# Linear attention in two halves of heads, and expert rows made already transposed and centred

### What is the reference?

```python
def _phi(x): return softplus(x) + 1e-6
x = x + cross_attention(layernorm(x), ctx)          # 16 heads of 64, 257 keys
# causal linear attention, 16 heads of 16, T = 32
q, k, v = heads(xn @ Wq.T), heads(xn @ Wk.T), heads(xn @ Wv.T)   # xn = layernorm(x)
qf, kf = _phi(q), _phi(k)
num[t] = qf[t] . sum_{s<=t} kf[s] (x) v[s];  den[t] = qf[t] . sum_{s<=t} kf[s] + 1e-6
x = x + (num / den) @ Wo.T
# 8 experts of 352, top 2, scale 2.5, and 2 shared; router logits from layernorm(x)
x = x + ffn(layernorm(x))
```

### What was edited?

- q and k features are made per half of the heads (et), q and k of a half side by side in one bank; softplus is max(x, log(1 + exp(min(x, 40))) + 1e-6).
- Scores are products of 32 partitions (two heads) by 64 columns; the query features are kept in two copies, even heads and odd heads (parity), in place of the eight copies of each half.
- Wo is centred over its outputs once (lwo_c) and the residual's rows are centred on GpSimd; products with these put the centred rows of the third layernorm, transposed, straight into PSUM. The untransposed rows are still made, after them, for the moments and the residual.
- Small values of root and router are moved to PSUM; the pieces of chunks 3 to 9 are made high at other places; chunk 6 is loaded after pv_made instead of o_made; fewer keep_warm.

```diff
-HIGH_AFTER = {1: ((5, 1), (5, 2)), 2: ((6, 0), (6, 1)), ...}
+HIGH_AFTER = {1: ((6, 0),), 2: ((6, 1), (6, 2)), 3: ((7, 0), (7, 1)), ...}
-WARM = {"start": 9, "norm": 8, "features": 7, "mask": 1, "halves": 1, "divide": 3, "copy": 2, "center": 4}
+WARM = {"start": 9, "norm": 8, "features": 3, "mask": 1, "divide": 2, "copy": 1, "center": 1}
...
+        root_steps = [ps[:, bank, 480:482] for bank in (1, O_BANK, Y_BANK)]
+        rl = ps[:, LOG_BANK, 2 * E:6 * E].rearrange("p (i e) -> p i e", e=E)
+        rsm = ps[:, LOG_BANK, 8 * E:9 * E]
 # SyncE, before chunk 6
-                    sp.wait_ge(o_made, 1)
+                    sp.wait_ge(pv_made, KC)
 # GpSimd, after low(0..2)
-            (qx of its heads)
+            pool.wait_ge(rows_kept, 1)
+            pool.wait_ge(xT_made, 2 * KC)
+            nc.gpsimd.tensor_tensor(xn[:], x2[:], mv[:, 1, 0:1].broadcast_to([P, D]), ALU.subtract
+                                    ).then_inc(x2_centred, 1)
 # ScalarE
+            high(3, 0)
             guess(1)
+            high(3, 1)
             copy_rowsT(1)
-            (feature_abs, feature_exp, feature_log for 0 and 1; qx of its heads)
+            for et in range(KC):
+                rest = ps[:, LIN_BANK[et], 2 * P:4 * P]
+                act.wait_ge(capped, et + 1)
+                nc.scalar.activation(rest, rest, ACT.Exp).then_inc(soft_exp, 1)
+                act.wait_ge(soft_exp, et + 1)
+                nc.scalar.activation(soft[:, et, :], rest, ACT.Ln, bias=1.0).then_inc(soft_log, 1)
             ...
+            for j in range(2):
+                nc.scalar.activation(qp[:, 1, j, :], ps[:, LIN_BANK[1], 2 * P:3 * P], ACT.Identity,
+                                     scale=parity[:, j:j + 1]).then_inc(qp_ready["scalar"], 1)
+            high(3, 2)
             for i in range(2):
                 high(4, i)
             act.wait_ge(oT_made, 1)
             copy(oT[:, 0, :], ps[:, OT_BANK[0], 0:P]).then_inc(oT_ready["scalar"], 1)
+            for kc in range(KC):
+                act.wait_ge(yT_made, kc + 1)
+                copy(x3_h[:, kc, :], ps[:, ROWS_BANK[2][kc], 0:P]).then_inc(x3_high, 1)
+            guess(2)
             high(4, 2)
-            high(5, 0)
-            guess(2)
-            (x3_h, after transposed rows)
             ...
             silu(0)
+            high(5, 0)
             silu(1)
+            high(5, 1)
+            high(5, 2)
 # VectorE
+            dve.wait_ge(ld["lw"], 16)
+            st.link(V.tensor_reduce(lwo_mean[:, :, 0], lw[:, 3], AX.X, ALU.add))
+            st.link(V.tensor_scalar(lwo_mean[:, :, 1], lwo_mean[:, :, 0], 1.0 / D, None, ALU.mult))
+            V.tensor_tensor(lwo_c[:], lw[:, 3], lwo_mean[:, :, 1:2].broadcast_to([P, KC, D]), ALU.subtract
+                            ).then_inc(lwo_centred, 1)
             dve.wait_ge(ld["bv"], 16)
             ...
+            def cap(et):
+                dve.wait_ge(lin_made, et + 1)
+                V.tensor_scalar(ps[:, LIN_BANK[et], 2 * P:4 * P], ps[:, LIN_BANK[et], 0:2 * P], SOFT_CAP, None, ALU.min
+                                ).then_inc(capped, 1)
+            def features(et):
+                dve.wait_ge(soft_log, et + 1)
+                z = ps[:, LIN_BANK[et], 0:2 * P]
+                V.scalar_tensor_tensor(kf[:, et, :], soft[:, et, P:2 * P], EPS, z[:, P:2 * P],
+                                       ALU.add, ALU.max).then_inc(kf_ready, 1)
+                V.scalar_tensor_tensor(ps[:, LIN_BANK[et], 2 * P:3 * P], soft[:, et, 0:P], EPS, z[:, 0:P],
+                                       ALU.add, ALU.max).then_inc(q_soft, 1)
+            cap(0)
+            cap(1)
+            features(0)
+            ...
+            V.tensor_tensor(qp[:, 0], ps[:, LIN_BANK[0], None, 2 * P:3 * P].broadcast_to([P, 2, P]),
+                            parity[:, :, None].broadcast_to([P, 2, P]), ALU.mult).then_inc(qp_ready["vector"], 1)
+            features(1)
+            masked(0)
+            masked(1)
             ...
-            dve.wait_ge(y_made, 1)
-            moments(2, ps[:, Y_BANK, 0:D])
-            for w in halves():
-                V.tensor_scalar(xn[:, w], ps[:, Y_BANK, w], mv[:, 2, 0:1], None, ALU.subtract).then_inc(xn_ready, 1)
-            half_variance(2)
             (x3_l)
+            dve.wait_ge(y_made, 1)
+            moments(2, ps[:, Y_BANK, 0:D])
+            half_variance(2)
             inverse_root(2)
             ...
-                st.add(V.scalar_tensor_tensor(rsm[:, 3:4], top8[:, 0, 0:1], top8[:, 0, 1:2], rsm[:, 2:3],
+                st.add(V.tensor_scalar(rsm[:, 3:4], top8[:, 0, 0:1], top8[:, 0, 1:2], tiny[:],
                                               ALU.add, ALU.add))
 # TensorE
+            def linear_scores(et):
                 for b in range(NB):
                     w = slice(T * b, T * b + T)
-                    ins = mm(ps[w, SC_BANK[et], 0:D], feat[:, 1, et, w], qx[et][:, :, w], start=True, stop=True)
+                    for r in range(P // T):
+                        rows = slice(T * r, T * r + T)
+                        ins = mm(ps[w, SC_BANK + r, 2 * T * et:2 * T * et + 2 * T], kf[rows, et, w],
+                                 qp[rows, et, :, w], start=True, stop=True)
             ...
+            linear_scores(0)
+            mm(ps[:, Y_BANK, 0:D], ident[:], x2[:], start=True, stop=False)
+            keep_warm(WARM["mask"], 4)
+            (wait for kf, qp of half 1 and am of half 0)
+            linear_scores(1)
+            numerators(0)
+            numerators(1)
+            keep_warm(WARM["divide"], 1)
             transpose_rows(OT_BANK, o, o_ready, 0, oT_made)
+            pe.wait_ge(x2_centred, 1)
+            for dt in range(KC):
+                w = slice(dt * P, (dt + 1) * P)
+                mm(ps[:, ROWS_BANK[2][dt], 0:P], xn[:, w], ident[:], start=True, stop=False)
+            keep_warm(WARM["copy"], 1)
+            pe.wait_ge(lwo_centred, 1)
             for kc, who in enumerate(("scalar", "vector")):
                 pe.wait_ge(oT_ready[who], 1)
+                for dt in range(KC):
+                    ins = mm(ps[:, ROWS_BANK[2][dt], 0:P], lwo_c[:, kc, dt * P:(dt + 1) * P], oT[:, kc, :],
+                             start=False, stop=kc == KC - 1)
+                    if kc == KC - 1:
+                        ins.then_inc(yT_made, 1)
+            for kc in range(KC):
                 ins = mm(ps[:, Y_BANK, 0:D], oT[:, kc, :], lw[:, 3, kc, :], start=False, stop=kc == KC - 1)
             ins.then_inc(y_made, 1)
-            keep_warm(WARM["center"], 6)
-            transpose_rows(ROWS_BANK[2], xn, xn_ready, 2 * KC, xT_made)
+            keep_warm(WARM["center"], 1)
```

More of the change, by code:

```diff
@@ L146, in build @@
         of_head = sb("of_head", [P, LH // KC])
+        parity = sb("parity", [P, 2])
         zero = sb("zero", [P, 1])
@@ L158, in build @@
         lw = sb("lw", [P, 4, KC, D])
+        lwo_c = sb("lwo_c", [P, KC, D])
+        lwo_mean = sb("lwo_mean", [P, KC, 2])
         x = sb("x", [P, D])
@@ L169, in build @@
         mv = sb("mv", [P, 3, 2])
-        lnt = sb("lnt", [P, 3, 4])
+        lnt = sb("lnt", [P, 3, 2])
         qb_heads = sb("qb_heads", [P, P])
@@ L181, in build @@
         den = sb("den", [P, KC, 2, LH // KC])
-        rl = sb("rl", [P, 4, E])
-        rsm = sb("rsm", [P, 8])
+        top_logit = sb("top_logit", [P, 1])
+        rsum_e = sb("rsum_e", [P, 1])
+        route_by = sb("route_by", [P, 1])
+        tiny = sb("tiny", [P, 1])
+        others = sb("others", [P, E])
         top8 = sb("top8", [P, 2, E])
@@ L198, in build @@
         place["at"] = PROBS
[L199 to L202, removed]
+        soft = sb("soft", [P, KC, 2 * P])
+        kf = sb("kf", [P, KC, P])
+        qp = sb("qp", [P, KC, 2, P])
         am = sb("am", [P, KC, LH // KC, T])
@@ L250, in build @@
         ATT_BANK = ((4, 5), (6, 7))
-        O_BANK, LIN_BANK, V_BANK = 1, (6, 3), 7
-        SC_BANK, PV_BANK, Y_BANK = (0, 2), (1, 4), 3
+        O_BANK, LIN_BANK, V_BANK = 1, (6, 7), 5
+        SC_BANK, PV_BANK, Y_BANK = 0, (4, 5), 6
         ROWS_BANK = ((0, 3), (2, 5), (4, 5))
-        OT_BANK, LOG_BANK, DOWN_BANK = (5, 0), 7, 6
+        OT_BANK, LOG_BANK, DOWN_BANK = (7, 0), 7, 6
         def f32(ap):
@@ L306, in build @@
         v_made = sem("values_made")
[L307 to L310, removed]
+        capped = sem("features_capped")
+        soft_exp = sem("feature_exponentials_ready")
+        soft_log = sem("feature_logarithms_ready")
+        parity_ready = sem("parity_ready")
         v_ready = sem("values_ready")
-        feat_ready = sem("features_ready")
-        qx_ready = {e: sem(f"head_queries_ready_by_{e}") for e in QX_BY}
+        q_soft = sem("query_features_ready")
+        kf_ready = sem("key_features_ready")
+        qp_ready = {e: sem(f"parity_queries_ready_by_{e}") for e in ("vector", "scalar")}
         sc_made = sem("linear_scores_made")
@@ L319, in build @@
```

(109 more changed lines are left out.)

37 lines of the change are left out of this document (10 added, 27 removed).

### Where does the old version spend its time?

The page is one execution under the profiler, slowest core; times in us unless marked ns, Lnnn a source line. Parts: engine busy times, 40 slices in busy tenths (PEclk is TensorE's granted clock), DMA queues, the critical chain, the costliest instruction groups (busy, mean ns, idle before and its releaser), DMA issues.

```text
span 112.3 us, 2433 instructions; the slowest of 8 cores (109.8 to 112.3 us)
## 1 busy us (share of the span) xinstructions
PE 103.0 (92%) x940; PEld 92.3 (82%) x940; DVE 58.0 (52%) x161; ACT 61.1 (54%) x139; POOL 77.4 (69%) x75
## 2 busy tenths in 40 slices
PE   4939999979999999999997978989999999999990
PEld 4919998758889898887995956969989999999990
DVE  0430048799868959640317395368972344313431
ACT  4100029353739677997602599464559668664520
POOL 5300019899999495789994079999507999999900
PEclk9999999999999999999999999999999999999999
DMA  3799997999899617400799999700003910000001
GB/s 54 55 254 401 190 293 178 315 367 349 275 332 352 258 49 253 173 0 0 259 292 278 299 286 381 311 7 6 0 0 105 347 61 0 6 0 0 0 0 47
DMA packets 5564, 19.18 MB, mean 171 GB/s; under 512 B 1073, under 2 KB 2866, under 8 KB 4018
## 3 DMA queue, kind: packets, MB, share of 16 engines
q1 hardware_dynamic: 5410, 19.03, 54.0%
q10 hardware_dynamic: 144, 0.00, 0.1%
HBM read 18.90 MB, written 0.13 MB: 170 GB/s over the span
## 4 chain that ended last, share of the span: by engine, by line
PE 71%; DVE 16%; DMA 6%; issue 2%; ACT 2%; SPq 0%
PE ps L954 7%; DMA wq<-in_wqT 6%; PE ps L956 6%; PE ps L955 6%; PE ps L979 6%; PE ps L1024 4%; PE ps L1234 4%; PE ps L1229 4%; PE ps L1228 4%; PE ps L1070 4%; PE ps L993 3%; PE ps L1139 3%; PE ps L1084 3%; PE ps L1244 3%; PE ps L1027 2%; PE ps L1152 2%
## 5 line engine op out<-in xcount | busy, mean ns | idle before, releaser
L493 POOL TENSOR_TENSOR fw_l<-fw_raw,fw_h 128x768 fp32r<-128x768 f32 (+2 forms) x30 | 50.2, 1717 | 7.5 <-ACT fw_h L521 7.5
L521 ACT ACTIVATE fw_h<-fw_raw 128x768 fp32r<-128x768 f32 (+2 forms) x30 | 21.9, 791 | 0.0
L928 DVE TENSOR_TENSOR hT_l<-ps,hT_h 128x384 fp32r<-128x384 f32 (+1 forms) x10 | 5.3, 530 | 16.2 <-ACT hT_h L521 16.1
L1228 PE MATMUL ps<-fw_h,x_h 128*128 128x384 f32 (+1 forms) x38 | 13.3, 351 | 0.2 <-ACT x_h L521 0.2
L962 PE MATMUL ps<-ident 128*128 128x128 f32 x70 | 11.4, 318 | 1.6 <-POOL ident L435 1.6
L1229 PE MATMUL ps<-fw_l,x_h 128*128 128x384 f32 (+1 forms) x38 | 12.6, 333 | 0.0
L962 PEld LDWEIGHTS ps<-ident 128*128 128x128 f32 x70 | 10.6, 228 | 2.2 <-POOL ident L435 1.6
L559 ACT ACTIVATE ps<-ps,mx 128x257 f32<-128x257 f32 x16 | 7.1, 447 | 5.8 <-DVE mx L768 3.7
L657 ACT ACTIVATE sg<-ps,lnt 128x384 f32<-128x384 f32 (+1 forms) x10 | 5.4, 555 | 7.9 <-PE ps L1234 6.1
L1234 PE MATMUL ps<-fw_h,x_l 128*128 128x384 f32 (+1 forms) x38 | 9.7, 336 | 0.0
L453 POOL COPY bkd<-bk_sb 64x8 f32<-64x8 f32 x2 | 0.4, 194 | 12.2 <-DMA bk_sb<-in_bk 12.2
(11 more groups left out here) (149 smaller groups left out, 246.8 us busy)
## 6 DMA issues: line engine op xcount, KB each, us to landing
fw_raw<-in_ffn SPq DMA_DIRECT2D x9, 1152.0 KB, 12.5
ct<-in_ctxT SPq DMA_DIRECT2D x4, 258.0 KB, 12.1
wq<-in_wqT SPq DMA_DIRECT2D x2, 512.0 KB, 7.6
wk<-in_wk SPq DMA_DIRECT2D x2, 512.0 KB, 10.0
cn<-in_ctx SPq DMA_DIRECT2D x4, 256.0 KB, 10.3
wv<-in_wvT SPq DMA_DIRECT2D x1, 1024.0 KB, 15.0
wo<-in_woT SPq DMA_DIRECT2D x1, 1024.0 KB, 15.2
lw<-in_lwT SPq DMA_DIRECT2D x1, 1024.0 KB, 17.2
```

The lines of the kernel that those rows point to most:

```text
L493: nc.gpsimd.tensor_tensor(fw_l[s][:, w], fw_raw[s][:, w], f32(fw_h[s][:, w]), ALU.subtract).then_inc(fw_low, 1)
L521: return nc.scalar.activation(dst, src, ACT.Identity)
L1228: mm(dst, x3_h[:, kc, :], weights(fw_h, kc), start=kc == 0, stop=False)
```

### How fast was the old version?

| | |
|---|---|
| time before, median of 3 | 114.14 us (113.42 to 114.23) |
| the profiled execution's own time | 114.13 us |
| its span on the slowest core | 112.3 us (cores 109.8 to 112.3) |
| granted TensorE clock | 1.0 on seven cores, 0.997 on one |
| PE, PEld busy | 103.0 us (92%), 92.3 us (82%) |
| DVE, ACT, POOL busy | 58.0 (52%), 61.1 (54%), 77.4 us (69%) |

### Did it help?

Change in run time: +2.6%.

The changed kernel took 117.25 us (median of 5, 116.45 to 122.79) against 113.91 us of the kernel before. It is slower by 2.6 per cent, ratio 1.026 with a 95% interval of 1.021 to 1.032. That ratio takes the three executions in which neither half of the chip was slowed (median 116.92 us); in the experiments' rounds cores 0 to 3 had a lower granted clock in nearly every execution of every kernel, so there the medians of all executions are compared. The forecast was 110.8 us.

The account below looks back on a forecast made before the run. TensorE was taken as the limit, waiting on a serial VectorE and ScalarE chain up to the experts' first product, then nearly full. Gains of 2.7 + 0.6, about 3.3 us, gave 110.8 us, range 109.2 to 112.9.

Parts of the forecast that it names:

- the overlap inside the linear attention: Linear attention in two halves, the second trailing by one engine's work: output rows transposed near 69.5 instead of 71.78, 2.3 us.
- The scores start on time: Linear attention: features of the first half of the heads let scores start 3.7 us after the projections begin.
- The one-column sum: Routing: the 1.81 us sum becomes an op into PSUM of about 0.2 us.
- The wait that was to go: Experts: hidden rows come near 77.9, before TensorE asks, so its 0.6 us wait goes.
- the 3.3 forecast: Total gain forecast for the kernel, about 3.3 us: 2.7 + 0.6.
- the sum's two terms: Experts' first product starting near 72.5 instead of 75.2, 2.7 us, and TensorE's wait on the hidden rows going, 0.6 us.
- The named way to no gain: Second layernorm's guess behind chunk 3's split: chunk 3 lands near 62 us rather than 58, time about 114.5 us.

### Why was the prediction wrong?

**The main cause.** TensorE ran out of loaded code, and on most cores its clock halved behind the stop. Its instructions come in blocks of 16 KB, 256 instructions, nearly all of them loads or products. In the changed kernel one block holds hardly anything but the linear attention's numerators, 256 records that are issued in 1.5 us, and the next block can be used only 3.4 to 5.1 us after they begin. So every core stops behind them for 1.4 to 3.2 us with no semaphore to wait for, and goes on 1.3 to 1.5 us after a 16 KB packet of code has landed. On 7 of 8 cores the granted clock then fell to 1.2 GHz.

Of the two, the clock costs more. Where the stop came without the half clock, on four cores in two traces of the changed kernel, the stretch from the projections to the experts took 11.6 to 12.2 us, still less than the 13.7 us of the kernel before; two of these cores, with full clock from 12 us on, had spans of 109.0 us where the kernel before has 109.8 to 112.3. With the half clock behind the stop it took 13.1 to 17.8 us. The kernel before has the same number of numerator products, but its block boundary falls 85 records into them and the block behind it lasts 7.9 us.

That this is the cause was shown both ways. With 56 instructions taken out ahead, by issuing the same columns of filler (products without use) as fewer and wider products, the changed kernel had no stop in this stretch and no half clock behind the numerators, and took 113.41 us against 115.03 of the kernel before. With 15 tiny products without use (32 by 32 by 18 columns, 60 instructions) put into a wait of the kernel before, it stopped as well on seven of eight cores and took 119.72 us against 115.91. Why the packet comes earlier on one core than on another is open. The Trainium skill, "Runtime: NRT & Kernel Launch", section "Instruction fetch mechanics", says that code is refilled in 16 KiB blocks of 256 instructions; the packets of 16,384 bytes and the period of the stops (records 1467 and 1723) agree. It also calls the cost of a crossing mostly hidden; here it was hidden where a block lasted 7.9 us and was not where it lasted 1.5 or 3.0 us, and the measurement decides.

**The step that failed.** It is the overlap inside the linear attention: TensorE's own stop for code, and the half clock behind it, stood in the sum at nothing. The prediction put the numerators' end near 68.8 us and said that "the output rows are transposed near 69.5 instead of 71.78", that is 7.9 us after the projections begin, as if TensorE issued whenever its semaphores allow. On the core whose clock held it was 9.2 us, with 1.5 us of stop in it. With the boundary moved by the wide filler it was 7.6 us (59.18 to 66.76), so the engines' durations had been summed well and even cautiously: the whole stretch from projections to experts shrank from 13.7 to 10.3 us, 3.4 us where 2.7 were forecast. The kernel as changed had 11.8 us on the core of its first trace whose clock held there, and 13.7 to 16.3 us on the three others that were not slowed throughout.

**The clock was left out.** Filler was cut, and the prediction gave a falling clock no price and no chance. Less filler alone did no harm: with the boundary moved by issuing the same scarce columns as wider products, no core was at half clock in that stretch, and with it moved by 50 tiny products none fell behind the numerators, though two were at half clock ahead of them, from 65 us. And filler does not protect: with its counts put back as before, in the changed kernel, the stop stayed, all eight cores fell and the time rose to 122.85 us against 115.82.

**The scores start on time.** The scores were to start on the first half of the heads. Forecast 3.7 us after the projections begin; measured 3.67 us (59.42 to 63.09 on core 3). Making the features in two halves did what was said.

**The router.** The one-column sum was forecast to shrink from 1.81 to about 0.2 us by going to PSUM, and it takes 0.27 us. But that PSUM is the reason isn't shown, and another is likelier. Before, it took 1.88 us, and on all eight cores it began with a piece that GpSimd worked on and ended with it within 0.03 us (78.17 to 80.05 us against 78.17 to 80.03 on one core). In the changed kernel, on a core with full clock, GpSimd was idle beside the sum (from 75.17 us), and the small copy ahead of it, SBUF to SBUF, took 0.71 us instead of 0.28 and ended at 75.19 us, again with GpSimd's piece, as on all eight cores of the first trace. The sum was also changed to read one tensor in place of two. The Trainium skill, "SBUF — State Buffer", section "SBUF: two separate sides", says that GpSimd and some VectorE operations, those with two SBUF inputs among them, hold one port pair for a whole instruction and block each other; both these ends agree with it.

**The wait that was to go.** The prediction said that the hidden rows come "before TensorE asks, so its 0.6 us wait goes". The wait became 1.3 us and the time from the experts' first product to the end rose from 36.9 to 37.8 us, with or without the stop. TensorE is there earlier, but ScalarE stands between: once the logits' exponential is done it loads the table for silu (1.28 us) and then works on chunk 5's high pieces (0.84 and 1.58 us) between the first silus, so the first hidden rows' high part comes late:

```profile
74.20 1.28 ACT L649 ACT_TABLE_LOAD   x1
75.49 0.58 ACT L649 ACTIVATE sg<-ps,lnt 128x384 f32<-128x384 f32 x1
75.97 0.84 ACT L532 ACTIVATE fw_h<-fw_raw 128x768 fp32r<-128x768 f32 x1
76.71 0.57 ACT L649 ACTIVATE sg<-ps,lnt 128x384 f32<-128x384 f32 x1
77.17 1.58 ACT L532 ACTIVATE fw_h<-fw_raw 128x768 fp32r<-128x768 f32 x2
78.64 0.58 ACT L649 ACTIVATE sg<-ps,lnt 128x384 f32<-128x384 f32 x1
79.10 0.88 ACT L532 ACTIVATE hT_h<-ps 128x384 fp32r<-128x384 f32 x2
```

(ScalarE's timeline in the changed kernel, on a core at full clock.) Moving those pieces behind the first hidden rows (in a kernel that also had 70 tiny products) took that wait away and made another of about 1 us on GpSimd's low pieces near the end, with a stretch of 38.2 us or more. So 0.9 us of the 3.4 are given back. That leaves 2.5 us at full clock, and 1.6 us in the measured time of the kernel with wide filler: less than the 3.3 forecast even without the stop. Of the sum's two terms, then, 2.7 us was too small by 0.7, and the 0.6 us gain was a loss of 0.9.

**The named way to no gain**, a late chunk 3 of the experts' weights that holds up the second layernorm, did not happen. ScalarE waited 1.5 us for chunk 3 on one core looked at, but the second layernorm's guess followed its variance at once (56.91 to 57.13 us).

**The late load of chunks 6 and 7** was a suspect too, as it starts when the numerators end, beside the code's packet. The changed kernels with the boundary moved keep it and have no stop there, and the kernel before with 15 tiny products does not have it and stops.

### What carries over to other kernels?

Count TensorE's records as well as its time: an fp32 product is four (two passes of a load and a product), and 256 of them are a block. Where a block holds mostly small products and is issued in 3 us or less (1.5 and 3.0 us here), look for idle time put down to "issue" at the same record on all cores, and move the boundary: by merging products that cost the same time in fewer instructions rather than by adding any, and look at every other boundary afterwards. A longer block is no guarantee: with 50 tiny products two cores stopped at an early boundary more than 8 us after the block ahead of it was begun, as its packet came late. A measured loss of a few per cent from a change that shortens the chain may be only where its code happens to lie; a run with the code shifted tells it from a fault of the idea.

### What did the runs show of the hardware?

- Where TensorE stopped, the next block of code was usable 3.4 to 5.1 us after the current one was begun in the changed kernel's first trace, and up to 6.4 us in the kernel before with 15 tiny products (66.83 to 73.20 us on core 4). The 16 KB packet itself takes 0.9 to 1.2 us of that. In every stop of over 1 us at such a boundary, in all runs, TensorE went on 1.3 to 1.6 us after the packet had landed.
- The stop is at the same record on every core, though not of the same length (1.4 to 3.2 us idle).
- A stop of 2.6 us between starts, in the kernel before with 15 tiny products, was followed by half clock on core 6; one of 1.4 us on core 7 of the same run was not. Length alone does not tell: in the changed kernel run again, one of 1.7 us was followed by half clock on core 5 and another of 1.7 us on core 6 was not.
- Passes of fp32 products of 32 by 32 by 18 columns were issued at about 12 ns each, with the load alongside: 128 in 1.6 us.
